# Levels 2 and 3 of a multi-scale convolution: each group's dynamic taps and attention output moved between the next group's convolution taps, and both levels' attention output in one matmul

### Which function is being tuned?

```python
def att(x):                              # _conv_att2
    f_att, f_idt = x[:, :16], x[:, 16:]
    pooled = f_att.mean(axis=(2, 3))
    hdn = gelu(pooled @ kg_w1.T + kg_b1)
    ker = (hdn @ kg_w2.T + kg_b2).reshape(b, 16, 1, 3, 3)   # one 3x3 kernel per image and channel
    out_dk = depthwise(f_att, ker)
    out_lk = conv(f_att, lk_filter, pad=6)                  # 13x13, 16 -> 16 channels
    return conv1x1(concat([out_lk + out_dk, f_idt]), fus_w, fus_b)

for i in range(4):
    y = group_norm(x)
    if i > 0:
        y = y.reshape(bb, cc, hh // 2**i, 2**i, ww // 2**i, 2**i).mean(axis=(3, 5)); d = 2 * (i + 1) + 1
    y = relu(conv(y, ds_w3[i], ds_b3[i], pad=d, dil=d))     # 3x3, dilated
    feats.append(conv1x1(y, ds_w1[i], ds_b1[i]))
out = att(feats[0]) + sum(upsample(att(feats[i]), 2**i) for i in (1, 2, 3))
x = x + conv1x1(out, fin_w, fin_b)
...
```

### What does the change do?

- The loops over groups are written out on every engine.
- TensorE, in group g: the level 3 convolution taps of g; then 18 steps, each one level 2 convolution tap of g, followed in steps 0 to 11 by two dynamic taps of group g - 1, and in steps 14 to 17 by two attention outputs of g - 1; then the 16 attention channels of both levels, the plain products (now behind them) and the fixed taps of g. After the last group its dynamic taps and attention outputs follow alone.
- `lh` and `ll` hold both levels side by side, so an attention output is one product of 160 columns for each half and pixel position, instead of one of 32 and one of 128.
- `z` has two buffers; the addition of level 3 into level 2 (`upsample`) comes once after all attention outputs, and the store follows it.
- VectorE and ScalarE follow the same order; VectorE adds with one instruction per level and pixel position instead of two.

The helpers `fixed_taps`, `dynamic_taps`, `conv`, `attention`, `pointwise` and `plain` hold the same products as before otherwise.

```diff
-            z = {lv: sb(f"z{lv}", [P, G, half[lv], SIDE[lv]], stack=st) for lv in order}
-            lh = {lv: sb(f"lh{lv}", [P, G, NBQ[lv]], F32R, stack=st) for lv in order}
-            ll = {lv: sb(f"ll{lv}", [P, G, NBQ[lv]], F32R, stack=st) for lv in order}
+            z = {lv: sb(f"z{lv}", [P, 2, G, half[lv], SIDE[lv]], stack=st) for lv in order}
+            KB = {lv: NB[lv] * NQ[lv] for lv in order}
+            AT = {2: 0, 3: KB[2]}
+            KJ = KB[2] + KB[3]
+            lh = sb("lhj", [P, 2, G, KJ], F32R, stack=st)
+            ll = sb("llj", [P, 2, G, KJ], F32R, stack=st)
...
-            QF, QY = NI1, NI1 + 4
-            Q = QY + 16
+            QI, QY = 4, 4 + NI1
+            Q = QY + 8
...
+                    def filtered(g):
                         act.wait_ge(lk_f, g + 1)
                         for lv in order:
-                            act.activation(lh[lv][:, :, :].rearrange("p g (n q) -> p g n q", q=NQ[lv]), ps_lk[lv],
-                                           ACT.Identity).then_inc(l_h, 1)
+                            for hf in range(2):
+                                act.activation(lh[:, hf, :, AT[lv]:AT[lv] + KB[lv]].rearrange(
+                                    "p g (n q) -> p g n q", q=NQ[lv]), ps_lk[lv][:, :, NB[lv] * hf:NB[lv] * (hf + 1), :],
+                                    ACT.Identity).then_inc(l_h, 1)
+                    def body(g, prev):
+                        if g is not None:
+                            for k in range(NI1 - 1):
+                                relu(g, k)
+                        if prev is not None:
+                            filtered(prev)
+                        if g is None:
+                            return
+                        relu(g, NI1 - 1)
+                        features(g, 0)
+                        chain_act(act, g, NI1, chain, hdn_s)
+                        features(g, 1)
+                        if g + 1 < NG:
...
+                    def add_attention(g, p):
+                        dr, dc = PIX[p]
+                        dve.wait_ge(qful, Q * g + QY + p + 1)
+                        if p == 0:
+                            dve.wait_ge(qfree, 2 + Q * g + QY)
+                        src = ps_q[:, p % 2, 0:G * KJ].rearrange("p (g k) -> p g k", g=G)
+                        for lv in order:
+                            v = z[lv][:, g % 2, :, dr::2, dc::4]
+                            ins = dve.tensor_tensor(v, v, src[:, :, AT[lv]:AT[lv] + KB[lv]].rearrange(
+                                "p g (n q) -> p g n q", q=NQ[lv]), ALU.add)
+                        ins.then_inc(qfree, 1)
...
+                    def body(g, prev):
+                        if g is not None:
+                            for k in range(NI1 - 1):
+                                r_high(g, k)
+                        if prev is not None:
+                            filtered(prev)
+                            for p in range(8):
+                                add_attention(prev, p)
+                        if g is not None:
+                            r_high(g, NI1 - 1)
+                            chain_pooled_dve(dve, g, ((3, G), (2, G)), pooled_s, chain)
+                        if prev is not None:
+                            upsample(prev)
+                        if g is None:
+                            return
+                        features(g, 0)
+                        if g + 1 < NG:
+                            dve.wait_ge(n_l, NI1 * (g + 1))
+                            norm(g + 1)
                         chain_taps_dve(dve, g, NI1, chain, ker_s)
+                        features(g, 1)
+                        if g > 1:
+                            dve.wait_ge(zst, 16 + 32 * G * (g - 1))
+                        for k in range(NI1):
+                            plain(g, k)
                         dve.wait_ge(ker_s, g + 1)
...
+                    still = [(pb, cb) for pb in range(NPB) for cb in range(NCB) if (pb, cb) not in DYN]
+                    def fixed_taps(g):
+                        pe.wait_ge(l_l, 2 + 4 * g)
                         for m, (pb, cb) in enumerate(still):
                             v = (slice(None), slice(None), slice(pb, pb + NJ), slice(cb, cb + NQ[2]))
                             product(pe, ps_j, lk_h[:, pb, cb, :], lk_l[:, pb, cb, :], fjh[v], fjl[v], m == 0, False)
-                        for at, k in enumerate(made):
-                            lv, j = items[k]
-                            n, q = half[lv], NQ[lv]
+                    def dynamic_taps(g, at, ms):
+                        k = made[at]
+                        lv, j = items[k]
+                        n, q = half[lv], NQ[lv]
+                        if ms[0] == 0:
                             dyn.at(pe, g, DSTEPS * (at + 1))
...
+                        for m in ms:
+                            pb, cb = DYN[m]
+                            v = (slice(None), j, slice(pb, pb + n), slice(cb, cb + q))
+                            if k == NI1 - 1:
+                                wh, wl = lk_h[:, pb, cb, :], lk_l[:, pb, cb, :]
+                            else:
+                                wh, wl = dt_h[:, k % G, m, :], dt_l[:, k % G, m, :]
+                            mm = product(pe, ps_lk[lv][:, j], wh, wl, fh[lv][v], fl[lv][v], False, m == ND - 1)
+                        if ms[-1] == ND - 1:
+                            if at == 0:
                                 mm.then_inc(dt_f, 1)
...
+                            if at == NI1 - 1:
+                                mm.then_inc(lk_f, 1)
+                    def conv(g, k, t):
+                        lv, j, o = convs[k]
+                        s, d, n = SIDE[lv], DIL[lv], half[lv]
+                        if t == 0:
                             pe.wait_ge(n_l, NI1 * g + (G if lv == 3 else NI1))
                             pe.wait_ge(mfree, NI1 * g + (G if lv == 3 else G + 1 + j))
-                            o = o.rearrange("p (g r c) -> p g r c", g=G, c=s) if lv == 3 else \
-                                o.rearrange("p (r c) -> p r c", c=s)
-                            sel = slice(None) if lv == 3 else j
+                        o = o.rearrange("p (g r c) -> p g r c", g=G, c=s) if lv == 3 else \
+                            o.rearrange("p (r c) -> p r c", c=s)
+                        sel = slice(None) if lv == 3 else j
+                        o0 = (t // 3) * d * plen[lv] + (t % 3) * d
+                        vh, vl = (a[lv][:, :, o0:o0 + n * plen[lv]].rearrange(
+                            "p g (r c) -> p g r c", c=plen[lv])[:, sel, :, 0:s] for a in (nh, nl))
+                        mm = product(pe, o, w3h[:, lv - 1, t, :], w3l[:, lv - 1, t, :], vh, vl, t == 0, t == 8)
+                        if t == 8:
+                            mm.then_inc(main, 1)
+                    def attention(g, p):
+                        dr, dc = PIX[p]
+                        if p == 0:
+                            pe.wait_ge(l_l, 2 + 4 * (g + 1))
+                        pe.wait_ge(qfree, Q * g + QY + p + 1)
+                        for hf in range(2):
+                            w = slice(slot(dr, dc) * P + C * (1 - hf), slot(dr, dc) * P + C * (1 - hf) + P)
+                            mm = product(pe, ps_q[:, p % 2, 0:G * KJ], ga_h[:, w], ga_l[:, w],
+                                         lh[:, hf, :, :].rearrange("p g k -> p (g k)"),
+                                         ll[:, hf, :, :].rearrange("p g k -> p (g k)"), hf == 0, hf == 1)
+                        mm.then_inc(qful, 1)
+                    def pointwise(g, k):
+                        lv = order[k]
+                        pe.wait_ge(r_l, 2 * G + NI1 * g + (G if k == 0 else NI1))
+                        pe.wait_ge(qfree, Q * g + 2 * k + 2)
+                        n, q = NB[lv], NQ[lv] + 2
+                        for m, (dr, dc) in enumerate(PIX):
+                            a = 112 - ATT * slot(dr, dc)
+                            for hf in range(2):
+                                v = (slice(hf * C, hf * C + C), slice(None), slice(dr, None, 2),
+                                     slice(dc, dc + 4 * q - 3, 4))
+                                w = (v[0], lv - 1, slice(a, a + P))
+                                mm = product(pe, ps_q[:, hf, 0:G * n * q].rearrange("p (g n q) -> p g n q", g=G, q=q),
+                                             fa_h[w], fa_l[w], rh[lv][v], rl[lv][v], m == 0, m == 7)
+                                if m == 7:
+                                    mm.then_inc(qful, 1)
+                            if k == 0 and m == 3:
+                                chain_hidden(pe, g, NI1, 2, pooled_s, chain)
+                    def plain(g, k):
+                        lv, j = items[k]
+                        pe.wait_ge(qfree, Q * g + QI + k + 1)
+                        v = (slice(None), j, slice(None), slice(2, 2 + SIDE[lv]))
```

(155 more changed lines are left out.)

47 lines of the change are left out of this document (16 added, 31 removed).

### Where does the old version spend its time?

The page is one execution under the profiler, slowest core; times in us unless marked ns, Lnnn a source line. Parts: engine busy times, 40 slices in busy tenths (PEclk is TensorE's granted clock), DMA queues, the critical chain, the costliest instruction groups (busy, mean ns, idle before and its releaser), DMA issues. The chain is left out here.

```text
span 3148.8 us, 40061 instructions
## 1 busy us (share of the span) xinstructions
PE 2765.8 (88%) x12454; PEld 2229.6 (71%) x12454; DVE 2168.2 (69%) x3067; ACT 992.0 (32%) x1598; POOL 640.5 (20%) x732
## 2 busy tenths in 40 slices
PE   0499999996999979999999878888894899999998
PEld 0366666765878868888888756777773677777776
DVE  7444444432444348888888778888876899999998
ACT  1111111110000018777777632222211323333332
POOL 5444444422111023433334310000000100000000
PEclk9999999998677669999999989999996999999999
DMA  4322222200000049999999613333335233333332
GB/s 73 97 69 69 69 69 69 69 22 18 12 5 11 7 69 202 214 214 214 214 213 214 171 72 122 124 123 137 138 137 201 65 99 99 113 95 104 113 91 76
DMA packets 288692, 337.89 MB, mean 107 GB/s; under 512 B 24816, under 2 KB 243824, under 8 KB 274288
## 3 DMA queue, kind: packets, MB, share of 16 engines
q1 hardware_dynamic: 285072, 336.15, 40.1%
q10 hardware_dynamic: 3552, 0.89, 0.1%
HBM read 211.60 MB, written 122.62 MB: 106 GB/s over the span
## 5 line engine op out<-in xcount | busy, mean ns | idle before, releaser
L373 PE MATMUL ps_all<-vh,u_h 128*128 128x512 f32 x960 | 384.6, 401 | 30.0 <-DVE vl L2554 30.0
L375 PE MATMUL ps_all<-vh,u_l 128*128 128x512 f32 x960 | 383.3, 399 | 0.0
L374 PE MATMUL ps_all<-vl,u_h 128*128 128x512 f32 x960 | 382.7, 399 | 0.0
L2463 ACT ACTIVATE vh<-rt,gn 128x528 fp32r<-128x528 f32 x192 | 130.4, 727 | 446.7 <-DVE rt L2531 321.0
L373 PE MATMUL ps_all<-vh,t_h 128*128 128x512 f32 x576 | 230.8, 401 | 21.3 <-DVE vl L1612 21.3
L373 PEld LDWEIGHTS ps_all<-vh,u_h 128*128 128x128 f32 x960 | 180.9, 188 | 83.5 <-issue 37.1
L375 PE MATMUL ps_all<-vh,t_l 128*128 128x512 f32 x576 | 229.4, 398 | 0.0
L374 PE MATMUL ps_all<-vl,t_h 128*128 128x512 f32 x576 | 229.2, 398 | 0.0
L375 PEld LDWEIGHTS ps_all<-vh,u_l 128*128 128x128 f32 x960 | 180.9, 188 | 46.2
L374 PEld LDWEIGHTS ps_all<-vl,u_h 128*128 128x128 f32 x960 | 181.0, 189 | 45.4
L373 PE MATMUL ps_all<-nh,w3h 128*128 128x512 f32 (+1 forms) x396 | 161.2, 407 | 33.1 <-POOL nl L1072 25.3
(11 more groups left out here) (378 smaller groups left out, 6891.8 us busy)
## 6 DMA issues: line engine op xcount, KB each, us to landing
xc<-in_x SPq DMA_DIRECT2D x128, 256.0 KB, 3.9
xr<-in_x SPq DMA_DIRECT2D x128, 256.0 KB, 4.3
x_layer<-xr SPq DMA_DIRECT2D x64, 512.0 KB, 2.7
xq<-x_layer SPq DMA_DIRECT2D x32, 1024.0 KB, 4.9
x_layer<-xq SPq DMA_DIRECT2D x32, 1024.0 KB, 3.8
out<-ot SPq DMA_DIRECT2D x64, 512.0 KB, 5.1
xw<-in_x SPq DMA_DIRECT2D x112, 288.0 KB, 5.0
xw<-x_layer SPq DMA_DIRECT2D x16, 1152.0 KB, 8.7
```

Of the source, the lines that this page charges most:

```text
L373: pe.matmul(o, wh, xh, start=first, stop=False, skip_group_check=True)
L374: pe.matmul(o, wh, xl, start=False, stop=False, skip_group_check=True)
L375: return pe.matmul(o, wl, xh, start=False, stop=last, skip_group_check=True)
L2463: act.activation(vh[:, v % 2, n, :, :].rearrange("p a b -> p (a b)"), rt[:, n, :, :].rearrange("p a b -> p (a b)"), ACT.Identity, scale=gn ...
```

### How fast was the old version?

| | before |
|---|---|
| median of 3 runs | 3150.77 us |
| profiled execution | 3150.63 us, span 3148.8 us |
| TensorE matmul (PE) busy | 2765.8 us, 88% |
| weight load (PEld) busy | 2229.6 us, 71% |
| VectorE (DVE) busy | 2168.2 us, 69% |
| ScalarE (ACT) busy | 992.0 us, 32% |
| GpSimd (POOL) busy | 640.5 us, 20% |
| DMA | 337.89 MB, mean 107 GB/s |

### What was expected?

TensorE's queue and clock were taken to bound levels 2 and 3. Savings of 3 x 13 + 10 (last group) + 8 = 57 us, less some 5, gave 52 us: 3099 us, range 3070 to 3130.

### Did it help?

New time over old: 0.9693, so faster.

The changed kernel takes 3052.36 us (median of 4 runs, 3052.12 to 3053.34). The ratio to the kernel before, run beside it, is 0.9693 (95% interval 0.968 to 0.9706): 98 us or 3.1% faster.

What follows compares the result with a forecast made beforehand.

Steps and rivals of the forecast that it cites:

- one attention matmul for both levels: Attention on TensorE: 48 matmuls of 160 columns instead of 96, 0.21 us each, 10 us a group, 40 us in all.
- plain products moved, loops written out, fewer adds: Behind the attention channels: plain matmuls fill the 4.3 us pad wait, running about 4 us instead of 2; 8 us in all.
- allowed for new waits and a longer end: Whole kernel: some 5 us taken off the gain for waits on VectorE and the added end.
- 3 x 13 us: Mixed stretch in three of four groups: about 36 us instead of about 49, 13 us less in each.
- the clock in the mixture: Mixed stretch: a drop where the 32-column taps sit, the higher level later; about 36 us.
- one pulled down to 1.2: Mixed stretch: small matmuls pull the convolutions to 1.2 GHz; 49 us, and the halved attention is given back.
- The case of a clock that holds: Mixed stretch: convolutions hold the clock at 2.4 GHz; 14 + 120 x 0.12 = 28 us.
- columns per slot: Mixed stretch: by this measure the mix is fuller than the attention (50%) but sparser than the convolutions, so a drop is expected.
- The way to the other side: Clock at 1.2 GHz through mix and into fixed taps, which cost 8 us more a group: 3165 us; slower given 0.07.

Runs made afterwards that it cites:

- the kernel with blocks: The changed kernel with its lag and joint attention matmuls, but all convolution taps first, then all dynamic taps, then attention outputs: 3090.58 us, ratio 0.9812 against the kernel before.

### Why was the prediction right in direction and far too small?

The prediction was 3099 us (3070 to 3130), 52 us faster; measured were 3052 us, 98 us faster and below the range. The main cause of the outcome is that TensorE does fewer small matmuls in the attention (48 instead of 96 a group), and does the rest of them and the dynamic taps of three groups out of four at 2.4 instead of mostly 1.2 GHz: level 2 convolution, dynamic taps and attention of a group took 27.1 us where they had taken 48.7. By kernels that each had part of the change, in shares of 3150 us:

| part | predicted | measured |
|---|---|---|
| one attention matmul for both levels | 40 us | 43 us (0.9945 to 0.9809) |
| plain products moved, loops written out, fewer adds | 8 us | 17 us (1 to 0.9945) |
| small matmuls between the convolution taps of the next group | 9 us | 37 us (0.9809 to 0.9693) |
| allowed for new waits and a longer end | -5 us | about -1 us (no wait in the mixed stretches; TensorE idle behind the last attention 22.3 us instead of 21.3) |

The third line is the prediction's 3 x 13 us less the 3 x 10 that it had already counted in the first. The measured column depends on the order in which the parts are put in: with two attention matmuls kept, the interleaving brought 50 us (0.9945 to 0.9786), and the joint matmul inside it the last 29 (0.9786 to 0.9693).

**Right at the lower clock: the joint matmul.** The prediction took 0.21 us for each of 48 matmuls a group, whatever their columns, because attention runs at the lower clock. With no lag and two matmuls instead of one the kernel took 3130 us, with the joint one 3088. Between convolution taps, at the higher level, a saved matmul is worth only 0.11 us.

**Wrong, and the largest miss: the clock in the mixture.** The prediction worked out both ends, 28 us for a stretch whose convolutions hold the clock at 2.4 GHz and 49 us for one pulled down to 1.2, and settled on 36, as it expected the clock to fall where the 32-column taps stand. It did not fall. The 54 convolution matmuls, 72 dynamic-tap and 48 attention matmuls of a middle group took 27.1 us at a granted clock of 1.00 (also among the 32-column taps). The same work, with 96 attention matmuls, had taken 48.7 before. That is 9 us a group below the chosen 36, some 27 us in three groups. The case of a clock that holds, 28 us, was right to about 1 us: a small matmul costs 0.11 us there, not 0.12. With the same matmuls, the same lag and the same dependences, but the convolutions first, then all dynamic taps, then all attention outputs, the stretch took 37.2 us, the granted clock in its last two parts was 0.67 and then 0.50, and the kernel took 3091 us. Without any lag it was 3088 us. So the lag is only what makes the other matmuls available; the order on TensorE is what gains. The prediction argued from columns per slot and gave the attention 50%. That is the fill of its 128-column matmuls alone: with the 32-column ones the mean is 80 columns in a slot of 0.21 us, in which the level 3 convolution put 256.

**Busy time did not tell the level of the clock.** In the kernel before, TensorE's record was 96% busy in its attention (22.61 of 23.60 us) at a granted 0.50. On the kernel without the lag, padding those matmuls from 160 to 256 columns, with zeros that nobody reads, raised the clock to the higher level halfway through the attention and made the kernel 7.8 us faster (3087.7 to 3079.9). The Trainium skill (TensorE: Matmul & The Clock Gate, "What's actually happening") has a monitor set the clock by how busy TensorE has lately been and calls the lower state idle. The trace differs: a record that was 96% full of small matmuls stayed at 1.2 GHz, and the measurement decides.

**Wrong in size: the plain products.** The prediction gave them 2 us a group, the pad wait of 4.3 us less 2 us for running them at the lower clock. It took the pad wait as the gain and the plain products where they had stood as 2 us of matmuls, and overlooked two stalls of 0.98 and 0.60 us there, for VectorE's copies into `z`. Removing them from that place made its window 3.8 us shorter (8.8 to 5.0), and in the new place they cost 5.0 us (868.03 to 872.04 and 1.0 us of wait), 0.7 more than the wait that they fill. A group as a whole became 5.3 us shorter at the same matmul count; what makes up the rest, and what the written-out loops and the fewer adds brought, were not separated.

**Left out: what the clock gives to the work behind.** The level 3 convolution used to follow the attention and began at the lower level: 5.4 us for its 27 matmuls (1051.57 to 1056.97). Now it follows the fixed taps and takes 3.5 us (889.77 to 893.31), about 1.8 us less in each of three groups.

Four misses come near the 47 us between 3099 and 3052: 27 us for the clock in the mixture, 9 for the plain products and what was measured with them, 4 for the allowance, 5 for the level 3 convolution. They come from different comparisons, so the agreement is a rough one.

**The way to the other side** (the clock low through the mixture and into the fixed taps, 3165 us; its own terms add up to about 3162) did not happen at all: the fixed taps took 18.1 us before (998.4 to 1016.5) and 17.7 after (872.0 to 889.8).

**The slot of a small matmul.** Every matmul here has its own weight load of 128 columns. From 32 to 160 streamed columns the distance from one to the next was 0.11 us at the higher level and 0.21 at the lower; with 256 it was 0.12 to 0.13 and 0.21. The Trainium skill (TensorE: Matmul & The Clock Gate, "LDWEIGHTS (loading the stationary operand)") puts a weight load's time in ns at its columns divided by 1.2, which is 107 ns for 128 columns. The distance of 0.11 us at the higher level agrees with that; the 0.21 at the lower level does not, and there the measurement decides. That the weight load is what sets the slot is not shown: no run changed the loads.

### What carries over to other kernels?

When TensorE is busy but its granted clock is 0.50, look at the columns of the matmuls there: a run of small ones can be merged (each that goes saves a whole slot, 0.21 us at the lower level and 0.11 at the higher) or set between matmuls of 512 columns, and lumps of 20 or so are fine enough. Both together are worth less than their sum: the joint matmul saved 43 us without the interleaving and about 30 inside it. A busy record does not tell the clock's level; read the granted clock of the stretch beside it. Ahead of such a change give both clock levels a price from the rows and let the range reach to both, and count what the work behind the stretch gains too.

### What did the runs show of the hardware that was not expected?

- Six matmuls of 32 columns after every three of 512 held the granted clock at 1.00, and so did 18 after 9. The dynamic taps alone fell to the lower level 2.1 us after their start in the kernel before (1016.5 to 1018.6), 4.1 us in the kernel with blocks (917.3 to 921.4) and 5.0 us in the one without the lag (902.1 to 907.1). Why these differ stays open.
- Zero columns added to a matmul made the kernel faster: 256 instead of 160 columns in 192 matmuls, 7.8 us. The granted clock rose within the attention, and at the higher level a matmul of 256 columns there started 0.12 us after the last, hardly more than one of 160 (0.11).
